# Self-attention of a four-part transformer kernel: the rows of heads 4 to 15 are placed by DMA transfers instead of selection matmuls, and the lead-in is rearranged

## The chip, the core and the metric

The kernel runs on one core of a Trainium2 chip, as one launch. The metric is the device time of that launch in microseconds. The core's engines are named as in the profile: PE multiplies matrices (PEld is its weight load), DVE is the vector engine, ACT the activation engine, POOL the general engine, and SP a sequencer that here only issues DMA transfers.

## What is computed

Four blocks run one after the other on `x` (4 batches, 1024 tokens, width 256). The first is a mixture of experts; it takes the first 645 us and isn't touched. The other three are transformer blocks with 16 heads of width 16. Two of them hold self-attention over all 1024 tokens, and it is these that matter here:

```python
def mha(x, ctx, wq, bq, wk, bk, wv, bv, wo, bo, mask=None):
    q = (x @ wq + bq).reshape(Bq, Nq, H, HD)          # H = 16, HD = 16, Nq = Nk = 1024
    k = (ctx @ wk + bk).reshape(Bq, Nk, H, HD)
    v = (ctx @ wv + bv).reshape(Bq, Nk, H, HD)
    scores = jnp.einsum('bqhd,bkhd->bhqk', q, k) / np.sqrt(HD)
    ...
    attn = jax.nn.softmax(scores.astype(jnp.float32), axis=-1)
    out = jnp.einsum('bhqk,bkhd->bqhd', attn, v).reshape(Bq, Nq, D)
    return out @ wo + bo
# per batch, in this order: L1 self-attention, L1 cross-attention (77 keys), L1 MLP,
# L2 self-attention, L2 cross-attention, L2 MLP, L3 cross-attention
```

## The kernel before

**Stages.** After the experts, a loop over the 4 batches runs seven modules: L1sa, L1ca, L1mlp, L2sa, L2ca, L2mlp, L3ca. So there are 8 self-attentions, 12 cross-attentions and 8 MLPs. `pass_schedule` writes out one list of steps for a batch, and each engine walks that list in order and does its share of each step; semaphores join the engines. The order of the list is therefore the order of every engine's queue.

**Stacks.** A score needs about single-precision accuracy from a fast one-pass format, so q and k are split into a high and a low part, and a head's scores are one product over 64 rows: `qs` holds q's high part twice and its low part once, `ks` matches them, and one more row of `qs` carries the row maximum that softmax subtracts. Two heads (a pair) lie in one stack, at partitions 0 and 64; there are 8 pairs, and a group is two pairs, that is four heads. The lead-in is the stretch from the transposes of the normalised tokens (step T) to the first scores:

- `P` (L1056): projection of q or k for half of the columns (c) and half of the tokens (n), four matmuls of one profile row; ACT evicts it twice (L1421 high part, L1424 whole), POOL subtracts to get the low part (L1937).
- `K` (L1076): for each pair two matmuls with a selection matrix `sel` put high and low rows in their places in PSUM, and one eviction on ACT (L1439, L1447) or DVE (L1779) writes the stack. A self-attention has 32 such stacks: 8 pairs, q and k, two halves of the tokens. With lower case letters in the step the two matmuls take 32 rows and four pairs run at a time in the array, with capitals they take all 128.
- `V` (L1066): the values, four steps.
- `A` (L1102): two matmuls of scores with queries on the partitions, only to find each row's maximum, which DVE reduces (L1791). There are 128 of these per self-attention, 16 for each of 4 groups and 2 token halves. After the first 16 DVE joins the halves (`both`, L1803), PE transposes (`M`, L1131), ACT copies, and four SP transfers put the maxima into `qs` (L669). For later halves SP sends the maxima in four small transfers after each block of tokens (L655).
- Then 64 **units** (group, token half, key block) follow: `S`, four score matmuls, whose exponentials ACT takes (L1470), and `PV`, the product with the values two units later. Two or three of the remaining `A` are put into each unit as long as there are any. 20 `A` stand ahead of the first unit.

**Queues.** SP issues, in the order of the list, the maxima, the sums, outputs and weights of finished groups (L678 to L695). The MLP's weights of 1 MB each go to `slot` 2 and 3: for L1 at the start of a batch (L636, L637), for L2 after the MLP of L1 (L709 to L712). `qh`, `ql`, `kh`, `kl` share their memory with the buffers of the exponentials (`probs`).

**Cross-attention** has 8 units, each with S (two matmuls of a pair of heads, twice), PV, DVE's copy of the output (`O`, L1823) and PE's transposes of it (`OT`, L1184) a unit later. **The MLP** transposes both token halves (T), splits them (ACT L1264, L1266; POOL L1854) and runs 8 `up` steps per half.

## Time and profile before

| | us |
|---|---|
| time, median of 3 runs | 3690.08 |
| lowest and highest of them | 3686.56, 3706.23 |
| the profiled execution's own time | 3701.89 |
| its span, first to last instruction | 3700.1 |
| experts, up to the first transposes of L1sa | 645 |
| one L2sa, transposes to last exponential | 213 |

The profiled execution is 11.8 us above the median of the runs, and 1.8 us of it lie outside the span. The page gives busy time by engine, then groups of instructions by source line; the timeline gives instructions in order of time, neighbours of one kind merged, with the idle time ahead of them and what ended it.

### The profile page before, as it was taken

What the parts mean: (1) busy time and instruction counts of PE and PEld (TensorE: products, weight loads), DVE (VectorE), ACT (ScalarE), POOL (GpSimd) and SP (SyncE); (2) the same over time, 40 slices, a digit from 0 to 9 for tenths busy, and PEclk for the clock granted to TensorE, in tenths of its full rate; (3) what the DMA queues carried; (4) which work ended last, traced back from release to release, by engine and by line L of the source; (5) the groups of instructions that cost most, each with busy time, mean ns of one, the idle gap of its engine ahead of it and who ended that gap; (6) DMA issues with size and microseconds to landing.
All of it is one profiled execution on the core that took longest, in us unless ns stands there. A gap on an engine that the chain in (4) does not pass through costs nothing.

```text
span 3700.1 us, 60840 instructions
## 1 busy us (share of the span) xinstructions
PE 3394.4 (92%) x22433; PEld 2000.9 (54%) x22433; DVE 2223.0 (60%) x3645; ACT 2302.2 (62%) x3983; POOL 871.0 (24%) x578
## 2 busy tenths in 40 slices
PE   8999998999899898998998889989998899899988
PEld 6767766444643564446444744455446444564465
DVE  2323324794397556953794559746955488549654
ACT  2333332787578555875786457865875578658764
POOL 0322322103400431015103420052024200340061
PEclk8989989999999999999999999999999999999999
DMA  5011012110100001110010010100100101000100
GB/s 184 1 36 35 2 36 63 32 16 26 39 8 14 13 13 57 14 30 31 13 16 15 12 57 11 22 26 26 14 19 13 58 7 26 24 28 11 22 13 13
DMA packets 226988, 101.25 MB, mean 27 GB/s; under 512 B 159951, under 2 KB 210322, under 8 KB 226582
## 3 DMA queue, kind: packets, MB, share of 16 engines
q1 hardware_dynamic: 201734, 77.21, 8.4%
q10 hardware_dynamic: 24976, 20.15, 1.8%
q8 instruction: 196, 3.21, 0.4%
q14 instruction: 82, 0.67, 0.1%
HBM read 79.31 MB, written 9.96 MB: 24 GB/s over the span
## 4 chain that ended last, share of the span: by engine, by line
PE 79%; DVE 12%; ACT 5%; issue 2%; POOL 1%; DMA 0%; SPq 0%; ACTq 0%; DVEq 0%; POOLq 0%
PE ps L736 76%; DVE mxh L1791 4%; PE ps L1184 2%; DVE ctxk L1740 2%; DVE ow L1823 1%; ACT probs L1470 1%; DVE tok L1526 1%; PE ps L1045 1%; DVE small L1510 1%; DVE x L1757 1%; DVE mx L1788 1%; POOL small L1847 1%; ACT qs L1439 1%; ACT whole L1424 1%; ACT hT L1256 1%
## 5 line engine op out<-in xcount | busy, mean ns | idle before, releaser
L1470 ACT ACTIVATE probs<-ps 128x512 f32<-128x512 f32 (+1 forms) x2176 | 1220.4, 639 | 222.3 <-PE ps L736 169.7
L1791 DVE TENSOR_REDUCE mxh<-ps 128x2 f32<-128x1024 f32 x1024 | 1232.1, 1220 | 101.2 <-PE ps L736 96.3
L736 PE MATMUL ps<-probs,v 128*32 128x256 f32 (+2 forms) x8064 | 732.8, 435 | 9.7 <-ACT probs L1470 6.3
L736 PE MATMUL ps<-ks,qs 64*128 64x512 f32 x2048 | 502.4, 491 | 51.5 <-DVE mxh L1791 23.3
L736 PEld LDWEIGHTS ps<-ks,qs 64*128 64x128 f32 x2048 | 193.0, 183 | 445.8 <-issue 347.7
L736 PE MATMUL ps<-qs,ks 64*128 64x512 f32 x2048 | 425.5, 413 | 4.0 <-DVE mxh L1791 3.0
L1911 POOL TENSOR_TENSOR hT<-hT,tok 128x512 f32<-128x512 f32 (+1 forms) x32 | 40.9, 1279 | 1221.1 <-DMA tok<-weights_of_outputs 1221.1
L736 PEld LDWEIGHTS ps<-probs,v 128*32 128x32 f32 (+1 forms) x8064 | 160.0, 107 | 302.7 <-ACT probs L1470 249.1
L736 PEld LDWEIGHTS ps<-qs,ks 64*128 64x128 f32 x2048 | 244.0, 184 | 127.6 <-ACT probs L1470 105.9
L1788 DVE TENSOR_REDUCE mx<-ps 128x4 f32<-128x312 f32 x384 | 166.3, 477 | 150.9 <-PE ps L736 147.4
L736 PE MATMUL ps<-hT,slot 128*128 128x512 f32 x448 | 235.5, 659 | 21.2 <-issue 8.5
L1439 ACT ACTIVATE qs<-ps,cols 128x512 fp32r<-128x512 f32 x288 | 180.4, 688 | 106.4 <-PE ps L736 106.0
L736 PE MATMUL ps<-slot,hT 128*128 128x256 f32 x896 | 217.6, 388 | 9.3 <-ACT hT L1485 9.3
L1847 POOL TENSOR_TENSOR small<-small 128x4 f32<-128x4 f32 x66 | 67.8, 1028 | 654.9 <-DVE small L1520 654.9
L1877 POOL TENSOR_TENSOR hidl<-hid,hidh 128x512 fp32r<-128x512 f32 x96 | 125.5, 1309 | 356.6 <-ACT hid L1348 356.4
L1757 DVE TENSOR_TENSOR x<-x,ps 128x512 f32<-128x512 f32 x80 | 54.9, 686 | 238.2 <-PE ps L736 238.2
L736 PEld LDWEIGHTS ps<-slot,hT 128*128 128x128 f32 x896 | 164.1, 190 | 60.0 <-issue 29.3
L1937 POOL TENSOR_TENSOR ql<-whole,qh 128x512 fp32r<-128x512 f32 x80 | 101.9, 1274 | 280.2 <-ACT whole L1424 280.2
L1345 ACT ACTIVATE hidh<-ps,cols 128x512 fp32r<-128x512 f32 x96 | 66.2, 689 | 162.6 <-PE ps L736 162.5
L1919 POOL TENSOR_TENSOR hidl<-hid,hidh 128x512 fp32r<-128x512 f32 x128 | 161.5, 1295 | 7.1 <-ACT hid L1494 5.8
L1045 PE MATMUL ps<-ident,tok 128*128 128x128 f32 x448 | 76.9, 310 | 80.4 <-DVE tok L1526 62.4
L736 PEld LDWEIGHTS ps<-kz,qs 128*128 128x128 f32 x768 | 123.1, 213 | 46.0 <-issue 17.6
(226 smaller groups left out, 5893.9 us busy)
## 6 DMA issues: line engine op xcount, KB each, us to landing
qs<-mx SPq DMA_DIRECT2D x896, 0.5 KB, 2.0
slot<-in_L_w SPq DMA_DIRECT2D x8, 1024.0 KB, 10.0
slot<-in_L_fc_w SPq DMA_DIRECT2D x8, 1024.0 KB, 5.2
hT<-ow SPq DMA_DIRECT2D x48, 128.0 KB, 2.7
tok<-weights_of_outputs SPq DMA_DIRECT2D x192, 32.0 KB, 1.9
xin<-in_x ACTq DMA_DIRECT2D x5, 1024.0 KB, 5.9
x_after_block<-x ACTq DMA_DIRECT2D x20, 256.0 KB, 2.3
xin<-x_after_block SPq DMA_DIRECT2D x5, 1024.0 KB, 5.5
```

Source lines behind the costliest of these rows:

```text
L736: return pe.matmul(out, lhsT, rhs, start=start, stop=stop)
L1045: ins = pe.transpose(ps[:, b, i * P:(i + 1) * P], tok[:, t, c * P:(c + 1) * P], ident[:])
L1184: ins = pe.transpose(ps[:, a, i * P:(i + 1) * P], ow[:, o:o + P], ident[:])
L1439: ins = act.activation(qs[:, pair, n * HALF:(n + 1) * HALF], ps[:, b, :], ACT.Identity, bias=qs_rows)
L1470: ins = act.activation(dst, src, ACT.Exp, scale=SCALE)
L1757: dve.tensor_tensor(xx, xx, src, ALU.add).then_inc(dve_done, M.add(dve_done, (tag, "x", t2)))
L1788: dve.tensor_reduce(mx[:, z, t, j0:j0 + GH], ps[:, a, 0:GH * SP_].rearrange("p (j s) -> p j s", s=SP_), AX.X, ALU.max, negate=True).then_i ...
L1791: dve.tensor_reduce(mxh[:, z, t, j // 2, j % 2, :], ps[:, a:a + 2, :], AX.X, ALU.max, negate=True).then_inc(dve_done, M.add(dve_done, name))
L1847: pool.tensor_tensor(rstd[:, tt], ve[:, tt], nhalf[:, tt], ALU.pow).then_inc(pool_done, M.add(pool_done, (tag, "rstd", h)))
L1877: pool.tensor_tensor(hidl0[:, (E * n + e) % 2, m % 4, :], hid0[:, m % 4, :], hidh0[:, (E * n + e) % 2, m % 4, :].bitcast(F32), ALU.subtrac ...
L1919: pool.tensor_tensor(hidl[:, n, m, :], hid[:, n, m, :], hidh[:, n, m, :].bitcast(F32), ALU.subtract).then_inc(pool_done, M.add(pool_done, ...
L1937: pool.tensor_tensor(lo[:, c, part], whole[:, whole_of(name)[0], 0:kn], hi[:, c, part].bitcast(F32), ALU.subtract).then_inc(pool_done, M.a ...
```

## The change

**Stacks by transfer.** Only the stacks of pairs 0 and 1 (group 0) are still made by selection matmuls: `K` steps with `dd--`, `aa--`. For group 1 (heads 4 to 7) and groups 2 and 3 (heads 8 to 15) SP copies the high and low parts straight from where P left them to their rows in `qs` and `ks` (`send_heads`). The weights' columns are permuted on the way in (`heads_apart`) so that 16 rows of one head of each pair lie at a stride of two partitions. A self-attention gets 28 such transfers: for group 1 twelve of 16 partitions by 2 pairs by 1024 numbers (128 KB each) and two of ones, all issued in the lead-in ("X", 1); for groups 2 and 3 twelve of 256 KB and two of ones, one in each of units 1 to 14 ("X", 2), each behind a wait for the exponentials of the unit before. The stacks have 48 rows for `A` and 49 for `S` instead of 64.

**Waits.** `A` of group 1 waits for `group_moved`, of groups 2 and 3 for `heads_moved`; ACT waits for `group_moved` ahead of unit 2, since the parts of the first columns lie in the third and fourth `probs` buffers. The parts of the last columns lie in slots 2 and 3, so the MLP's weights come later, in 8 pieces of 256 KB in units 17, 19, ... 31 ("X", 3).

**Order of the lead-in.** The first 16 `A` take key half 0 of both pairs for all blocks, then key half 1; projections, the two remaining `K` of pair 0 and 1, and V 0 to 2 stand between them. Only V 3 is left in the units.

**Elsewhere.** In cross-attention OT moves from ahead of PV to behind the second S of the unit. In the MLP's lead T of the second half moves behind the first two `up`; POOL's power for that half moves behind the first half's split; ACT takes high and whole of one block after the other.

```diff
         put(tag, ("T", 0), *[("load",)] * first, ("P", "q", 0, 0), ("P", "k", 0, 0), ("N", 1), ("T", 1), ("P", "q", 1, 0),
-            ("K", "dddd", "q", 0, 0), ("K", "aaaa", "k", 0, 0), ("P", "k", 0, 1), ("P", "q", 0, 1), ("V", 0), ("K", "ddaa", "k", 0, 1), *[("mask",)] * first)
+            ("K", "dd--", "q", 0, 0), ("K", "aa--", "k", 0, 0), *[("mask",)] * first)
...
-        beside = ([("P", "k", 1, 0)] + halves("q", 0, 1) + [("P", "q", 1, 1)] + halves("k", 1, 0) + [("P", "k", 1, 1)]
-                  + [w for k in halves("q", 1, 0, "A") + halves("q", 1, 1, "A") for w in (k, None)] + halves("k", 1, 1, "A"))
+        beside = {2: [("P", "k", 0, 1)], 4: [("P", "q", 0, 1)], 6: [pair_of("k", 1)],
+                  8: [("X", 1, which, e) for e in range(2) for which in "qk"] + [("P", "k", 1, 0)],
+                  10: [pair_of("q", 1), ("V", 0)], 12: [("P", "q", 1, 1)], 17: [("P", "k", 1, 1), ("add",)], 18: [("V", 1)], 20: [("V", 2)]}
+        paced = [("X", 2, which, e, i) for e in range(2) for which in "qk" for i in range(4 if which == "k" else 3)]
+        paced = {1 + i: [step] for i, step in enumerate(paced)}
+        for i in range(8):
+            paced[17 + 2 * i] = [("X", 3, i // 4, i % 4)]
...
-            if u < 3:
-                put(tag, ("V", u + 1))
+            if u == 0:
+                put(tag, ("V", 3))
...
-            if u > lag:
-                put(tag, ("OT",) + units[u - lag - 1][:2])
             if u >= lag:
                 put(tag, ("PV",) + units[u - lag], ("O",) + units[u - lag][:2])
             if u < len(units):
                 put(tag, ("S",) + units[u] + (2,), *last[4 * u + 2:4 * u + 4])
+            if u > lag:
+                put(tag, ("OT",) + units[u - lag - 1][:2])
...
-        put(follow, ("T", 0), ("N", 1), ("T", 1), *[("up", 0, m) for m in range(FM)])
+        put(follow, ("T", 0), ("N", 1), ("up", 0, 0), ("up", 0, 1), ("T", 1), *[("up", 0, m) for m in range(2, FM)])
...
+        def heads_of(tag, which, part, e):
+            c, first = (0, P // 2) if part == 1 else (1, 0)
+            dst, pairs = (qs, ks)[which == "k"], slice(PAIRS // KC // 2, PAIRS // KC) if part == 1 else slice(PAIRS // KC, PAIRS)
+            steady = [(ks[stacked(e, MAXROW, MAXROW + 1), pairs, :].bitcast(F32), ones[0:(pairs.stop - pairs.start) * N // 32, :])] * (which == "k")
+            return steady + [(dst[stacked(e, row, row + HD), pairs, :].bitcast(F32), tile[first + e:P:2, :].bitcast(F32))
+                             for tile, rows_at in zip(parts_of(tag, which, c), PLACES[which]) for row in rows_at]
...
+                def send_heads(tag, part, which, e, only=None):
+                    moved, c = group_moved if part == 1 else heads_moved, part - 1
+                    for n in range(NH):
+                        sp.wait_ge(pool_done, upto(pool_done, (tag, "P", which, c, n)))
...
+                            if g > 1:
+                                unit = sum(k[:2] == (tag, "S") for k in PASS[:PASS.index((tag, kind, g, n, *rest))]) // GH - 1
+                                sp.wait_ge(act_done, upto(act_done, (tag, "S", *UNITS[tag][unit - 1][2:5], GH - 1)))
...
+                            if g == 1:
+                                pe.wait_ge(group_moved, upto(group_moved, (tag, 1)))
+                            elif g > 1:
+                                pe.wait_ge(heads_moved, upto(heads_moved, (tag, 2)))
...
+                        if not cross and (u, j) == (PROBS_KEPT, 0):
+                            act.wait_ge(group_moved, upto(group_moved, (tag, 1)))
```

PE in the lead-in of an L2sa, behind the last projection ahead of the stacks: `sel` marks selection matmuls, `ks,qs` is an `A`, `hT,slot` a projection, `slot,hT` a V. Before:

```order
L736 MATMUL ps<-qh,sel 128x512 x4
L736 MATMUL ps<-ql,sel 128x512 x4
L736 MATMUL ps<-kh,sel 128x512 x4
L736 MATMUL ps<-kl,sel 128x512 x4
L736 MATMUL ps<-hT,slot_100 128x512 x4
L736 MATMUL ps<-slot_100,hT 128x256 x4
L736 MATMUL ps<-kh,sel 128x512 x4
L736 MATMUL ps<-kl,sel 128x512 x4
L736 MATMUL ps<-ks,qs 128x512 x2
```

The same place now:

```order
L803 MATMUL ps<-q0h,sel 128x512 x2
L803 MATMUL ps<-q0l,sel 128x512 x2
L803 MATMUL ps<-k0h,sel 128x512 x2
L803 MATMUL ps<-k0l,sel 128x512 x2
L803 MATMUL ps<-ks,qs 128x512 x4
L803 MATMUL ps<-hT,slot_108 128x512 x2
L803 MATMUL ps<-ks,qs 128x512 x4
L803 MATMUL ps<-hT,slot_108 128x512 x2
```

Two projections, a V and 16 of 24 selection matmuls no longer stand ahead of the first `A`.

PE in the units of an L1ca: `qs,kz` are scores (two matmuls a step), `ident,ow` is OT, `probs,v` is PV. Before:

```order
L1184 MATMUL ps<-ident,ow 128x128 x4
L736 MATMUL ps<-probs,v 32x512 x4
L736 MATMUL ps<-qs,kz 77x512 x4
L1184 MATMUL ps<-ident,ow 128x128 x4
L736 MATMUL ps<-probs,v 32x512 x4
```

Now:

```order
L803 MATMUL ps<-probs,v 32x512 x4
L803 MATMUL ps<-qs,kz 77x512 x2
L1258 MATMUL ps<-ident,ow 128x128 x4
L803 MATMUL ps<-qs,kz 77x512 x2
L803 MATMUL ps<-probs,v 32x512 x4
```

OT stands between the two scores instead of right ahead of PV.

SP in the first L1sa, from the load of the last weights to the first sums: `qs<-mrow` are the first maxima, `qs<-mx` later ones. Before:

```order
L636 DMA slot_102<-in_L_w 128x2x1024
L637 DMA slot_103<-in_L_w 128x8x256
L669 DMA qs<-mrow 1x4x128 x4
L655 DMA qs<-mx 1x128x1 x24
L678 DMA sums<-ow 32x1x16 x4
```

Now (the part of the first head of each pair is left out, it reads like the second):

```order
L706 DMA qs<-q0h 16x2x1024 x2
L706 DMA qs<-q0l 16x2x1024
L706 DMA ks<-ones 1x64x32
L706 DMA ks<-k0h 16x2x1024 x2
L706 DMA ks<-k0l 16x2x1024
L740 DMA qs<-mrow 1x4x128 x4
L693 DMA qs<-mx 1x128x1 x8
L706 DMA qs<-q1h 16x4x1024
L693 DMA qs<-mx 1x128x1 x4
L706 DMA qs<-q1h 16x4x1024
L706 DMA qs<-q1l 16x4x1024
L693 DMA qs<-mx 1x128x1 x4
```

The two weight loads are gone from here; 14 transfers of stacks stand ahead of the first maxima, 14 more among the later ones.

## Rows read from the trace of the kernel before

**Rows 1.** Page, head of part 1 and one group of part 5.

```profile
span 3700.1 us, 60840 instructions
PE 3394.4 (92%) x22433; PEld 2000.9 (54%) x22433; DVE 2223.0 (60%) x3645; ACT 2302.2 (62%) x3983; POOL 871.0 (24%) x578
...
L1791 DVE TENSOR_REDUCE mxh<-ps 128x2 f32<-128x1024 f32 x1024 | 1232.1, 1220 | 101.2 <-PE ps L736 96.3
```

**Rows 2.** Busy time by stretch, one L2sa and the head of an MLP.

```profile
core 0: us, PE busy (x) PEld busy (x) DVE busy (x) ACT busy (x) POOL busy (x), PEclk, DMA share, GB/s
988.80:1007.20 18.40, 15.18 (x70) 8.07 (x68) 7.50 (x19) 13.31 (x21) 7.38 (x6) 1.00 0.26 78
1007.20:1030.70 23.50, 22.27 (x82) 10.25 (x82) 18.84 (x16) 14.25 (x24) 8.37 (x4) 1.00 0.00 1
...
1035.20:1052.50 17.30, 14.73 (x96) 8.52 (x96) 13.11 (x15) 9.75 (x19) 0.00 (x0) 1.00 0.05 1
1052.50:1110.00 57.50, 57.27 (x554) 24.20 (x552) 56.46 (x60) 50.74 (x96) 0.00 (x0) 1.00 0.11 12
```

**Rows 3.** Timeline, lead-in of the first L2sa: start, us, engine, line, idle before.

```profile
995.45 1.88 PE L736 MATMUL ps<-hT,slot 128*128 128x512 f32 x4
...
997.26 0.51 PE L736 MATMUL ps<-qh,sel 32*128 32x512 f32 x4
...
1003.10 1.89 PE L736 MATMUL ps<-slot,hT 128*128 128x256 f32 x8
...
1007.24 0.50 PE L736 MATMUL ps<-ks,qs 64*128 64x512 f32 x2 [1.58 <-DVE ks L1779]
...
1007.77 1.22 DVE L1791 TENSOR_REDUCE mxh<-ps 128x2 f32<-128x1024 f32 x1 [0.69 <-PE ps L736]
```

**Rows 4.** Timeline, same lead-in, from the joined maxima to the first score.

```profile
1030.72 0.19 DVE L1803 TENSOR_TENSOR mx<-mxh 128x16 f32<-128x16 f32 x1
...
1031.65 2.45 SPq L669 DMA_DIRECT2D qs<-mrow  x4
...
1035.17 0.56 PE L736 MATMUL ps<-qs,ks 64*128 64x512 f32 x2 [0.49 <-DVE mxh L1791]
```

**Rows 5.** Page, part 6: DMA issues, KB each, median us to landing.

```profile
qs<-mx SPq DMA_DIRECT2D x896, 0.5 KB, 2.0
slot<-in_L_w SPq DMA_DIRECT2D x8, 1024.0 KB, 10.0
hT<-ow SPq DMA_DIRECT2D x48, 128.0 KB, 2.7
tok<-weights_of_outputs SPq DMA_DIRECT2D x192, 32.0 KB, 1.9
```

**Rows 6.** Timeline, units of the first L1ca and its end.

```profile
913.10 0.69 PE L736 MATMUL ps<-qs,kz 64*77 64x512 f32 x4
913.24 0.69 DVE L1823 COPY ow<-ps 128x512 f32<-128x512 f32 x1 [0.31 <-PE ps L736]
913.60 2.11 ACT L1468 ACTIVATE probs<-ps,mcolb 77x1024 f32<-77x1024 f32 x2 [0.41 <-PE ps L736]
914.08 0.63 PE L1184 MATMUL ps<-ident,ow 128*128 128x128 f32 x4 [0.28 <-DVE ow L1823]
914.63 1.06 PE L736 MATMUL ps<-probs,v 77*32 77x512 f32 x8
...
926.85 0.63 PE L1184 MATMUL ps<-ident,ow 128*128 128x128 f32 x4 [1.44 <-DVE ow L1823]
```

**Rows 7.** Timeline, head of the first MLP.

```profile
938.39 2.54 POOL L1854 TENSOR_TENSOR hTl<-whole,hTh 128x512 fp32r<-128x512 f32 x2
938.46 3.26 DVE L1526 TENSOR_SCALAR tok<-x,small 128x256 f32<-128x256 f32 x4 [1.12 <-POOL small L1847]
...
941.13 1.98 PE L1045 MATMUL ps<-ident,tok 128*128 128x128 f32 x7 [0.73 <-DVE tok L1526]
...
942.76 0.78 PE L736 MATMUL ps<-hTh,W1h 128*128 128x512 f32 x1
```

More of the change, by code:

```diff
@@ L166, in more @@
                 taken += 1
-        first_slot = GH * TPH
-        for i in range(first_slot):
-            more(i + 1)
-            put(tag, *[w for w in beside[i:i + 1] if w])
-        more(first_slot + 1)
-        put(tag, *beside[first_slot:], ("add",))
-        lead = first_slot + 4
-        more(lead)
+        lead = GH * TPH + 4
+        for i in range(1, lead + 1):
+            more(i)
+            put(tag, *beside.get(i, []))
         lag = 2
@@ L334, in constant_rows, with heads_apart @@
     return out
+def heads_apart(a, blocks):
+    import numpy as np
+    columns = np.arange(a.shape[-1])
+    for block in range(blocks):
+        for first, heads in ((P // 2, GH), (P, 2 * GH)):
+            at = block * D + first
+            columns[at:at + heads * HD] = at + np.arange(heads * HD).reshape(heads, HD).T.ravel()
+    return a[..., columns]
 def selections():
@@ L343, in selections @@
         out[2 * HD * pp, NSEL, [MASKROW, STACK + MASKROW]] = 1.0
-    for which, places in (("q", ((0, 16), (48,))), ("k", ((0, 48), (16,)))):
+    for which, places in PLACES.items():
         for part in range(2):
@@ L407, in build @@
         assert at[0] <= r2_end
+        kept = {(which, 0): [place(f"{which}0{part}", [P, N], F32R, offset=r2 + 4 * (PROBS_KEPT * GH * HALF + (2 * i + k) * N))
+                             for k, part in enumerate("hl")] for i, which in enumerate("qk")}
         at[0] = r2
@@ L446, in build @@
         hTl0 = place("hTl0", [P, KC, N], F32R, offset=at[0])
+        kept.update({(which, 1): [place(f"{which}1{part}", [P, N], F32R, offset=at[0] + 4 * (2 * 2048 + (2 * i + k) * N))
+                                  for k, part in enumerate("hl")] for i, which in enumerate("qk")})
         slot = [place(f"slot{i}", [P, 2048]) for i in range(4)]
@@ L657, in send_maxima @@
                                      ).then_inc(landed, M.add(landed, (tag, j - GH + 2) if t == TPH - 1 else None, LOADED))
-                def send_outputs(tag):
-                    for _, kind, g, n, *rest in [k for k in PASS if k[0] == tag and k[1] in ("both", "M", "O", "R", "W")]:
+                def send_heads(tag, part, which, e, only=None):
+                    moved, c = group_moved if part == 1 else heads_moved, part - 1
+                    for n in range(NH):
+                        sp.wait_ge(pool_done, upto(pool_done, (tag, "P", which, c, n)))
+                    transfers = heads_of(tag, which, part, e)
+                    for i, (dst, src) in enumerate(transfers):
+                        if only in (None, i):
+                            end = (tag, part) if (which, e, i) == ("k", 1, len(transfers) - 1) else None
+                            sp.dma_start(dst, src).then_inc(moved, M.add(moved, end, LOADED))
@@ new lines, in send_outputs @@
+                def send_outputs(tag):
+                    for _, kind, g, n, *rest in [k for k in PASS if k[0] == tag and k[1] in ("both", "M", "O", "R", "W", "X")]:
+                        if kind == "X":
+                            if g > 1:
+                                unit = sum(k[:2] == (tag, "S") for k in PASS[:PASS.index((tag, kind, g, n, *rest))]) // GH - 1
+                                sp.wait_ge(act_done, upto(act_done, (tag, "S", *UNITS[tag][unit - 1][2:5], GH - 1)))
+                            if g == 3:
+                                load_block(tag, n, *rest)
+                            else:
+                                send_heads(tag, g, n, *rest)
+                            continue
@@ L1032, in _ @@
                         pe.wait_ge(SLOT_OF[tag], upto(SLOT_OF[tag], LAST_LOAD[tag]))
-                    if kind in ("begin", "load", "mask", "N", "add", "O", "R", "W", "Q", "both", "zero", "context", "out", "split"):
+                    if kind in ("begin", "load", "mask", "N", "add", "O", "R", "W", "Q", "both", "zero", "context", "out", "split", "X"):
                         continue
@@ L1531, in _ @@
             dve.memset(zero, 0.0)
+            dve.memset(ones[:], 1.0)
             dve.wait_ge(constants_loaded, 6 * LOADED)
@@ L1980 @@
         arrays[n] = given(n)
+    for n, which in (("L1_sa_wq", 1), ("L1_sa_wk", 1), ("L2_qkv_w", 2)):
+        arrays[n] = heads_apart(arrays[n], which)
     arrays = {n: np.ascontiguousarray(a) for n, a in arrays.items()}
```

92 lines of the change are left out of this document (58 added, 34 removed).

## The prediction, as put on record before the changed kernel ran

> **What bounds the kernel now.** I read the page's busy shares first: PE is busy 92% of the span of 3700.1 us, but ACT and DVE only about 60% [rows 1]. Such a mean joins the experts with the attention, so I then took busy time by stretch for one L2sa. From the fifth unit on (the stretch of 57.5 us) PE works 57.27, DVE 56.46 and ACT 50.74 us: PE and DVE are both full, and nothing that the change takes out stands there [rows 2]. A unit has two `A`, each with one reduce of 1.22 us [rows 1], which is 2.44 us of the 2.47 us period (57.5 us over 23.3 units). So the steady units should not move. The reader is to see that the other stretches have room. Ahead of the first `A` DVE works 7.50 of 18.4 us; during the first sixteen reduces PE is the full engine (22.27 of 23.5 us) and DVE waits (18.84 busy); in the first four units neither is full (14.73 and 13.11 of 17.3) [rows 2]. An `A` done earlier is one fewer in front of the end, since DVE reduces all 128 of them one after the other. What counts in a self-attention is therefore when DVE's stream of reduces begins and how many holes it has until it is continuous.
>
> **Self-attention, ahead of the first reduce.** The transposes of this L2sa begin at 988.82, the first reduce at 1007.77 [rows 3], 18.95 us in. Of what stands between on PE the change moves away two projections of 1.88 us (3.7), V 0 of 1.89, and 16 of 24 selection matmuls; four of those in the 32-row form take 0.51 us, so four such rows make 2.0 us. PE's idle 1.58 us ahead of the first `A`, where it waits for DVE to evict `ks`, should also go, since there are two evictions in place of six [rows 3]. That is 9.2 us. The last eviction still takes its 0.7 us and its two semaphores, so I expect some 1.4 us of waiting to stay: 7.8 us earlier. Ends: 5 us, if the whole wait comes back and the projections' own evictions hold up the first stacks; 9.2, if none does.
>
> **The sixteen reduces** take 22.95 us from 1007.77 to 1030.72 [rows 3, 4]. DVE works 18.84 of them [rows 2]. PE still has to do there sixteen `A` of 0.50 [rows 3] to 0.63 us, four projections (7.5 us), eight selection matmuls (2 us) and V 0 (1.9): 19.4 to 21.5 us. I take 21.2, which is 1.75 us less; the ends are a gain of 4.1 (DVE without a hole) and none. So the sixteenth reduce ends 9.6 us earlier.
>
> **From there to the first score** runs the joining on DVE, M, ACT's copy, four DMA issues of 2.45 us and their landing: 4.45 us from 1030.72 to 1035.17 [rows 4]. It stays, but V 1 and V 2 now stand ahead of the first score on PE, some 1 us of which shows: the score comes 8.5 us earlier. **The first four units** take 17.3 us [rows 2], three of them with a V (about 1.9 us of PE [rows 3]). Now only one has a V, but they hold three `A` each, so DVE needs 12 x 1.22 = 14.6 us [rows 1], and I leave 2.1 us for holes: 16.7, a gain of 0.6. **Sum for a self-attention: 7.8 + 1.75 - 1 + 0.6 = 9.1 us**, times 8 is 73. Ends: 5 and 13 us (40 and 104). The engines freed later (ACT and DVE make 24 fewer evictions, most of them within the first 20 `A`) gain nothing in the steady units by the argument above.
>
> **What the transfers cost.** The first twelve go into SP's queue ahead of the first maxima. An issue of this kind takes 0.61 us (2.45 for four) [rows 4], 14 of them 8.6 us, issued from about 19.5 us in (behind the last wait for POOL's low part) to 28; the maxima are ready to be issued at about 33 us, so the issues are covered. The data is 12 x 128 KB. No row has this size into 16 partitions. The nearest is 32 KB into 16 partitions, 1.9 us, no more than the 2.0 us of half a KB, and 128 KB into 128 partitions, 2.7 us; 1024 KB take 10.0 us in the slowest group, which is 105 GB/s [rows 5]. By 0.7 us each above the fixed part the twelve take 9 us and are issue-bound; by 105 GB/s they take 15 us, and the maxima, queued behind them, land 1.5 us late. I take 0.5 us per self-attention, 4 us; ends 0 and 20 us.
>
> A rule speaks against this. The Trainium skill, "SBUF — State Buffer", section "Door 1: The DMA port swizzle", says that a transfer's rate depends on how many of 16 ports its partitions reach; a range of 16 aligned partitions reaches four, and the page measured 104 GB/s for that at 1 MiB. No row here shows such a range above 32 KB. By that rate the sum would be some 8 us smaller than mine (first maxima 1.5 us late in each of eight), which is inside the range.
>
> Groups 2 and 3 move 3 MB from unit 1 (about 42 us in) and are first wanted at unit 20 (about 94 us): 52 us, so 60 GB/s is enough. Their issues ride in SP's queue at one per unit, beside 112 small issues of maxima in 52 units (896 in 8 [rows 5]), 2.2 per unit. That is 3.2 x 0.61 = 1.95 us [rows 4] of a 2.47 us unit: it fits. New waits: PE ahead of `A` of groups 1 and 2, where it would hold up everything behind it; ACT ahead of unit 2; SP ahead of each part-2 transfer, for the unit before, with the next maxima behind it. By the times above the first three are over when they are reached, the last follows ACT by design. MLP weights in 8 pieces go out in units 17 to 31 and are wanted over 80 us later: nothing.
>
> **Cross-attention (12).** ACT works 2.11 us per unit and is idle 0.41; the copy on DVE (0.69, after 0.31 of waiting for PE), OT (0.63, after 0.28 of waiting for the copy) and PV (1.06) follow each other in a ring: OT must end before the next PV [rows 6]. OT behind the second score breaks it, and a unit falls to PE's own work, 1.06 + 0.69 + 0.63 = 2.38 at most and some 2.28 with the overlaps of neighbours, against 2.52. The units of the first token half wait for other things, so I count four units, 1.0 us, and most of the tail's 1.44 us of waiting ahead of an OT [rows 6]: 2.3 us, times 12 is 28. Ends: 0 and 2.9 (35).
>
> **MLP (8).** At its head POOL splits the first half from 938.39 behind its power for the second, 1.12 us of which DVE shows as waiting; beside the split DVE's four copies take 3.26 us, the second half's transposes follow them, and the first `up` starts at 942.76 [rows 7]. Now the split comes about 1.0 us earlier, and the first `up` needs it alone: 937.4 + 2.54 + 0.3 = 940.2, 2.5 us earlier. The transposes, eight of them, cost about 1.0 us between later `up`: 1.6 us, times 8 is 13. Ends: 0 and 2.6 (21).
>
> **Sum:** 73 - 4 + 28 + 13 = 110 us. The profiled execution (3701.89 us) would become 3592; it lies 11.8 us above the median, and the median of 3690.08 becomes **3580**.
>
> **Rivals.**
> (a) *The lead-in's gain is half used up*: PE, fuller now, waits for projections' evictions between the first `A`, since ACT evicts each of the four projections twice there while it works 14.25 of 23.5 us already [rows 2]. For it: the projections now stand between `A` whose PSUM they share. Against: 24 evictions are gone from ACT and DVE. 37 us less, 3617.
> (b) *The new orders in cross-attention and MLP are worth nothing*, because the first half's maxima and ACT set the units: 41 us less, 3621.
> (c) *SP's queue overfills in units 1 to 14*: if an issue of 16 x 4 rows takes twice as long as one of the maxima (1.2 us), a unit needs 2.5 of 2.47 us; the wait for the exponentials of the unit before adds to that. At worst each of 14 puts 0.6 us on the maxima's path, 8.4 us in eight, 67 us less: 3647. Against: maxima have some units of slack.
> (d) *Slower: transfers into 16 partitions are slow.* At a rate of 50 GB/s group 1 (1.57 MB) takes 31.5 us from 19.5, so the first maxima, queued behind it, come at 51 instead of 33: 17.7 us late; groups 2 and 3 take 63 us where there are 52: 10 us more. Of these 27.7 us per self-attention the whole gain (110 over eight) pays 13.8; 13.9 times 8 is 111 us lost: 3801. The sign turns at about 58 GB/s (13.3 us on the first wait and 1 on the second). Against: 105 GB/s is the slowest that a large transfer shows, and 32 KB into 16 partitions cost nothing extra [rows 5].
> (e) *The transfers run at 105 GB/s*, the slowest that a large one shows [rows 5]: the first maxima come 1.5 us late in each self-attention in place of 0.5: 3588, a part of the main case. The rule on ports of the Trainium skill ("SBUF — State Buffer", "Door 1: The DMA port swizzle") would give the same.
>
> **How the numbers follow.** Main case, with (e) in it, 0.62 ((e) by itself 0.25); (a) 0.17, (b) 0.07, (c) 0.07, (d) 0.05; 0.02 remain for gains above all ends. The main case's terms at their ends give 3690 - 160 = 3530 and 3690 - 20 = 3670, which don't meet together; 3540 to 3620 holds most of it and (a). To have 8 in 10 the range reaches over (a) and (b) to 3635. What a measurement can tell from no change is about 0.5%, 18.5 us: faster means under 3671.6, which all but (d) and bad mixtures of (a), (b) and (c) give: 0.90. Same 0.05, slower 0.05, which is (d).
>
> **What would show it.** Right: first reduce 10 to 13 us after the transposes (18.95 now); sixteen reduces in 20 to 22 us; first score about 38 us in (46.35 now); unit period still 2.47; no PE idle time put down to transfers of `qs` or `ks` at the first `A` of groups 1 and 2, and none of ACT's at unit 2; cross units of about 2.3 us; first `up` 2.5 us earlier. (a) shows as holes of PE between the first `A`, put down to ACT; (c) as scores waiting for maxima in units 5 to 20; (d) as the first score late behind the transfers of group 1. The prediction is wrong if the steady units change length, for instance because the transfers or the 48-row stacks change what an `A` costs on PE.

## The result, and the profile after

The changed kernel takes 3660.13 us (median of 18 runs, 3630.31 to 3688.77) against 3695.28 us (18 runs) before, a ratio of 0.9912 (95% interval 0.9888 to 0.9937). The ratio compares means and leaves out two of the changed kernel's runs, 3685.41 and 3688.77 us, that count as slow; with all 18 it is 0.9920. It is faster, by 33 us of the 110 forecast: 3660 lies above the range's end of 3635. Its runs spread twice as wide as those of the kernel before, and by and large they order by the granted clock: 3630.31 us at a mean of 0.948, 3652.35 at 0.941, 3675.77 at 0.933.

The profiled execution (3652.35 us) splits as follows; each figure is a sum over the stages of that kind, from the first transposes of one to those of the next.

| | forecast | from trace to trace |
|---|---|---|
| 8 self-attentions | -73, +4 for transfers | -16.3 |
| 12 cross-attentions | -28 | -28.9 |
| 8 MLPs | -13 | -2.6 |
| experts (untouched) | 0 | -1.7 |
| span | -110 | -49.5 (3700.1 to 3650.6) |

Inside the eight self-attentions the first score comes 68.4 us earlier in all (383.5 to 315.2 us from the transposes), and the stretch from there to the last exponential takes 52 us longer (1334.1 to 1386.1). The experts, which no kernel here changes, take 630 to 632 us in six of the 17 traces of this case and 641 to 646 in the others; two spans can differ by 15 us through them alone, so stages are compared below where a span would mislead.

The page's head and the reduce group, as in [rows 1]:

```profile
span 3650.6 us, 60177 instructions
PE 3380.2 (93%) x22049; PEld 1970.3 (54%) x22049; DVE 2187.3 (60%) x3614; ACT 2198.2 (60%) x3823; POOL 870.8 (24%) x578
...
L1868 DVE TENSOR_REDUCE mxh<-ps 128x2 f32<-128x1024 f32 x1024 | 1230.0, 1219 | 138.2 <-PE ps L803 133.6
```

ACT lost 104 us of work (2302.2 to 2198.2), and PE only 14, although 384 matmuls are gone. The reason is in busy time by stretch, here from one L2sa (transposes at 1735.6) and, in the last row, from the first L1sa; columns as in [rows 2], PEclk third from the right:

```profile
core 0: us, PE busy (x) PEld busy (x) DVE busy (x) ACT busy (x) POOL busy (x), PEclk, DMA share, GB/s
1746.60:1767.40 20.80, 18.75 (x70) 8.20 (x70) 18.58 (x16) 8.25 (x14) 5.27 (x5) 1.00 0.57 75
...
1773.20:1779.90 6.70, 4.83 (x22) 2.74 (x21) 3.48 (x4) 5.21 (x9) 1.26 (x1) 1.00 0.02 0
1779.90:1786.60 6.70, 5.55 (x29) 2.10 (x28) 5.89 (x7) 2.16 (x5) 0.00 (x0) 0.53 0.14 16
1786.60:1791.40 4.80, 4.80 (x34) 1.73 (x26) 2.56 (x4) 2.23 (x5) 0.00 (x0) 0.50 0.18 34
1795.20:1850.00 54.80, 53.08 (x508) 22.26 (x504) 50.97 (x56) 46.37 (x87) 0.00 (x0) 1.00 0.44 73
702.20:740.00 37.80, 37.80 (x218) 12.32 (x210) 22.34 (x24) 19.61 (x37) 0.00 (x0) 0.51 0.39 61
```

Some 45 us into the self-attention the granted clock of PE goes from 1.00 to 0.50 (2.4 to 1.2 GHz), and in the first L1sa it stays there until 739. At 0.50 PE has no idle time at all (37.80 of 37.80 us) and a unit takes 4.3 us in place of 2.47. In the kernel before the same stretches all show 1.00 [rows 2].

I took the clock in windows of 1 us from the first exponential to the last and counted a window of clock g as 2(1 - g) us at the lower level. In the units the eight self-attentions have, in order, 47.8, 13.7, 17.1, 13.7, 23.9, 13.6, 23.9 and 13.7 us, 167 us in all; the kernel before has none there (between the transposes and the first score it has 31 us, the changed kernel 48). The same count is given for each experiment below as "low clock".

### The profile page after: what moved, and what is told of

Its sections match the earlier page's. It is cut to its first block, busy times and chain, and to the rows that moved or that the text cites. A ratio compares the mean times of both kernels' runs of the same rounds, so it can differ in the third digit from the quotient of the medians.

```text
span 3650.6 us, 60177 instructions
## 1 busy us (share of the span) xinstructions
PE 3380.2 (93%) x22049; PEld 1970.3 (54%) x22049; DVE 2187.3 (60%) x3614; ACT 2198.2 (60%) x3823; POOL 870.8 (24%) x578
## 4 chain that ended last, share of the span: by engine, by line
PE 80%; DVE 9%; ACT 6%; POOL 2%; issue 2%; DMA 1%; SPq 0%; ACTq 0%; DVEq 0%
PE ps L803 76%; DVE mxh L1868 3%; DVE ctxk L1817 2%; PE ps L1258 2%; ACT probs L1546 1%; PE ps L1115 1%; DVE x L1834 1%; POOL hidl L1998 1%; DVE small L1586 1%; ACT qs L1513 1%; POOL hTl L1931 1%; DVE mx L1865 1%; DVE tok L1602 1%; ACT probs L1544 1%; PE ps L1269 1%
## 5 line engine op out<-in xcount | busy, mean ns | idle before, releaser
L803 PE MATMUL ps<-probs,v 128*32 128x256 f32 (+2 forms) x8064 | 762.0, 451 | 11.6 <-ACT probs L1546 6.3
L803 PE MATMUL ps<-ks,qs 48*128 48x512 f32 x2048 | 518.8, 512 | 37.4 <-DVE mxh L1868 16.0
L803 PE MATMUL ps<-qs,ks 49*128 49x512 f32 x2048 | 445.7, 430 | 5.8 <-ACT probs L1546 4.7
L803 PEld LDWEIGHTS ps<-ks,qs 48*128 48x128 f32 x2048 | 200.4, 193 | 451.1 <-issue 337.0
L803 PEld LDWEIGHTS ps<-qs,ks 49*128 49x128 f32 x2048 | 253.2, 194 | 137.4 <-ACT probs L1546 117.8
L1513 ACT ACTIVATE qs<-ps,cols 128x512 fp32r<-128x512 f32 x208 | 130.3, 687 | 79.6 <-PE ps L803 79.1
L803 PEld LDWEIGHTS ps<-hT,slot 128*128 128x128 f32 x448 | 84.4, 205 | 124.1 <-issue 97.3
L803 PE MATMUL ps<-W2h,hidh 128*128 128x256 f32 x512 | 145.8, 285 | 0.0
L803 PE MATMUL ps<-W2h,hidl 128*128 128x256 f32 x512 | 145.6, 284 | 0.0
```

The source lines that it names most:

```text
L803: return pe.matmul(out, lhsT, rhs, start=start, stop=stop)
L1513: ins = act.activation(qs[:, pair, n * HALF:(n + 1) * HALF], ps[:, b, :], ACT.Identity, bias=qs_rows)
```

## The experiments

**Theory C** at the outset: PE idles in the first units (4.83 of 6.70 us), the clock falls, and the units that follow are slow. **Rival X**: the transfers beside the units bring it down or hold them up.

### Where V stands

**e1**: V 1 to 3 back in the units.

```diff
-                  10: [pair_of("q", 1), ("V", 0)], 12: [("P", "q", 1, 1)], 17: [("P", "k", 1, 1), ("add",)], 18: [("V", 1)], 20: [("V", 2)]}
+                  10: [pair_of("q", 1), ("V", 0)], 12: [("P", "q", 1, 1)], 17: [("P", "k", 1, 1), ("add",)]}
...
-            if u == 0:
-                put(tag, ("V", 3))
+            if u < 3:
+                put(tag, ("V", u + 1))
```

> The changed kernel with V 1 to 3 back in units 0 to 2, as in the kernel before; all else as changed. Theory C (clock): in the changed kernel PE idles in the first units (works 4.83 of 6.7 us) and the granted clock then falls to 0.5 for 14 to 48 us in every self-attention; with a V of 1.9 us in each of three units PE works some 85%, as before the change, and the clock stays at 1.0 in the units. The first score comes 1 to 2 us earlier, the first four units take about 17 us, and a self-attention about 204 us in L2sa (208 now). Time about 3615. Rival X (the transfers bring the clock down or hold the units up, whatever PE does): the clock falls as now, about 3660 to 3670.

3641.66 us, ratio 0.9859 (0.9822 to 0.9897): by the medians faster than the changed kernel (the intervals just overlap), though less than expected. Low clock 38.1, 7.2, 3.4, 8.8, 3.4, 7.0, 7.1, 3.4 us. The falls that are left stand elsewhere. Without V ahead of the first score PE waits there for the maxima (2.99 us, timeline of the first L2sa). In the first L1sa 34 of the 38 us begin where PE waits 1.28 us ahead of a score, behind a block of maxima whose issues took SP 4.21 us in place of 2.4 (last two rows). The profile puts that wait down to DVE; that the late maxima are behind it is inferred from the order in time. This execution was the slowest of the four (3657.79 us), so the others may not have that fall.

```profile
1031.68 0.50 PE L803 MATMUL ps<-ks,qs 48*128 48x512 f32 x2
...
1036.90 0.86 PE L803 MATMUL ps<-qs,ks 49*128 49x512 f32 x2 [2.99 <-DMA qs<-mrow]
1037.69 3.78 PE L803 MATMUL ps<-slot,hT 128*128 128x256 f32 x8
...
749.07 4.21 SPq L693 DMA_DIRECT2D qs<-mx  x4
...
754.76 0.86 PE L803 MATMUL ps<-qs,ks 49*128 49x512 f32 x2 [1.28 <-DVE mxh L1868]
```

The V right behind the wait of 2.99 us takes 3.78 us, where a V in the kernel before takes 1.89 [rows 3].

**e3**: the kernel before, with V 1 and V 2 moved ahead of the first score and nothing else.

```diff
-        more(lead)
+        more(lead - 2)
+        put(tag, ("V", 1))
+        more(lead)
+        put(tag, ("V", 2))
...
-            if u < 3:
-                put(tag, ("V", u + 1))
+            if u == 0:
+                put(tag, ("V", 3))
```

> The kernel before with only V 1 and V 2 moved ahead of the first score, as the change has them; no transfers of stacks, no other order. Theory C: PE idles in units 0 to 2 here too and the clock falls to 0.5 some 50 us in, for over 10 us in most self-attentions: 3700 to 3760, slower than before. Rival X: no fall without the transfers; units 0 to 3 get 2 to 4 us shorter and the score 2 us later: 3680 to 3695.

3707.87 us, 1.0041 (1.0026 to 1.0056): slower, and the low clock is 10.2 us in each of the eight. By its trace the self-attentions take 29 us longer: 16 because the first score comes 2 us later, 12 between the first score and the last exponential, although two V fewer stand there. So the fall needs no transfer; rival X is out as its cause. But 10.2 us is less than any of the changed kernel's.

**e2** (first diff): filling the gap with work that nobody needs, and **e4** (second): one V fewer in the lead-in.

```diff
-                            for e in range(2):
+                            for e in list(range(2)) * (2 if (g, n) == (0, 1) and t in (1, 2) else 1):
                                 r = stacked(e, 0, MAXROW)
                                 ins = mm(ps[:, a + e, :], qs[r, pair, tt], ks[r, pair, i * HALF:(i + 1) * HALF])
```

```diff
-                  10: [pair_of("q", 1), ("V", 0)], 12: [("P", "q", 1, 1)], 17: [("P", "k", 1, 1), ("add",)], 18: [("V", 1)], 20: [("V", 2)]}
+                  10: [pair_of("q", 1), ("V", 0)], 12: [("P", "q", 1, 1)], 17: [("P", "k", 1, 1), ("add",)], 18: [("V", 1)]}
...
-            if u == 0:
-                put(tag, ("V", 3))
+            if u < 2:
+                put(tag, ("V", u + 2))
```

> The changed kernel in which eight A of units 0 to 2 multiply twice into the same place (the result is the same), about 4 us of PE work that nobody needs. Theory C: PE idles less, the clock doesn't fall or falls in fewer self-attentions, and the kernel with more work is faster than the changed one: 3605 to 3630. Rival X: more work and the same fall, 3660 to 3690.

> The changed kernel with V 1 in the lead-in and V 2 and V 3 in units 0 and 1. Theory C: PE has 15.6 us of work in four units where DVE has 14.6, so they balance; the clock holds, the four units take about 16 us, and this is the fastest of the four: about 3605. If one V less is enough for a fall, 3630 to 3660 with falls in some of the eight. Rival X: as now, 3660.

Neither came out as expected: e2 3681.87 us, 0.9967 (0.9945 to 0.9989), low clock 13.7 to 47.8 us; e4 3677.74, 0.9958 (0.9937 to 0.9978), low clock 6.8 to 37.5. An L2sa of e2, ahead of the fall and in it:

```profile
1788.80:1797.30 8.50, 6.86 (x35) 4.50 (x35) 4.62 (x6) 5.37 (x9) 3.09 (x1) 1.00 0.02 1
1797.70:1821.00 23.30, 22.62 (x121) 8.63 (x122) 15.31 (x16) 9.63 (x19) 0.00 (x0) 0.50 0.31 47
```

PE was busy 0.81 of the time ahead of the fall (0.72 in the changed kernel), and the clock went down all the same, for longer. Idle time as the profile counts it, theory C in its first form, isn't the whole cause.

### How many rows the products take

Among the things that the changed kernel has and e3 doesn't are stacks of 48 and 49 rows. **e5** gives the kernel before these rows and nothing else, **e6** does so to e3 (**rival R**).

```diff
-MAXROW = 32
-MASKROW = 33
+MAXROW = 48
+MASKROW = 49
...
-    for which, places in (("q", ((0, 16), (48,))), ("k", ((0, 48), (16,)))):
+    for which, places in (("q", ((0, 16), (32,))), ("k", ((0, 32), (16,)))):
...
-                                r = stacked(e, 0, STACK)
+                                r = stacked(e, 0, MAXROW)
...
-                            r = stacked(h % 2, 0, STACK)
+                            r = stacked(h % 2, 0, MAXROW + 1)
```

> The kernel before with the stacks laid out as in the changed kernel: the same values in 48 and 49 rows, and A and S multiply over those in place of 64. No transfers, no other order. Rival R (the narrower products): the fewer rows make the clock harder to hold or to win back, which shows here or in e6. Theory C says nothing of rows: no fall in the units, same time as before, 3685 to 3700.

> The kernel of e3_before_v_ahead with 48 and 49 rows. There the clock fell for 10.2 us in each of eight self-attentions; in the changed kernel for 13.6 to 47.8. Rival R: with fewer rows the fall lasts as long as in the changed kernel, 14 to 48 us and unevenly, and the time is 3730 to 3770. Rival X (transfers beside the units lengthen it): 10.2 us again in all, 3708.

e5: 3709.0 us, 1.0039 (1.002 to 1.0059), low clock 0 to 6.8 us: the rows alone bring short falls, and from the first exponential to the last the eight take 14 us longer in all (1329.9 to 1344.1). e6: 3768.32 us, 1.0219 (1.0183 to 1.0256), low clock 23.9 us in each of the eight. Busy time by stretch in the same self-attention, first e3, then e6:

```profile
1800.30:1806.80 6.50, 4.74 (x21) 3.20 (x22) 3.20 (x4) 5.02 (x10) 0.00 (x0) 0.97 0.02 0
1806.80:1815.80 9.00, 7.72 (x35) 2.71 (x33) 6.37 (x8) 3.15 (x6) 0.00 (x0) 0.50 0.06 0
1816.80:1850.00 33.20, 32.75 (x320) 13.86 (x316) 32.21 (x36) 28.34 (x53) 0.00 (x0) 1.00 0.10 10
```

```profile
1825.60:1832.10 6.50, 4.70 (x21) 3.18 (x22) 3.17 (x4) 5.02 (x10) 0.00 (x0) 0.97 0.01 0
1832.10:1841.10 9.00, 7.71 (x35) 2.76 (x33) 6.35 (x8) 3.19 (x7) 0.00 (x0) 0.50 0.06 0
1841.10:1854.80 13.70, 13.70 (x80) 4.67 (x82) 8.94 (x10) 6.54 (x13) 0.00 (x0) 0.50 0.05 2
1856.40:1876.00 19.60, 19.52 (x190) 8.23 (x192) 19.10 (x21) 17.35 (x33) 0.00 (x0) 1.00 0.09 9
```

The two first rows are alike in both: same work, same idle time, same fall. Then the clock of e3 is back, and that of e6 stays down 13.7 us longer, with PE busy for all of them. The rows of A and S cost nothing at full clock (a pair of A takes 0.50 us with 48 rows, first row of e1's fence, as with 64 [rows 3]); here they decide how long a fall lasts. The medians of these two kernels are 60 us apart, the self-attentions of their traces 49 (the experts account for 12 more). From the first exponential to the last, 43 us (1334.4 to 1377.8) go with 109 us more of low clock, 0.40 for each.

**e8**: the changed kernel with 64 rows (zeros sent into the rows that it leaves out), **e9**: the same in e4.

```diff
+            first_zero = MAXROW + (which == "k")
+            zeros = sel[0:4 * (STACK - first_zero), 0:NSEL, :].rearrange("p (a b) m -> p a (b m)", b=4)[:, 0:pairs.stop - pairs.start, 2 * P:4 * P]
+            steady = steady + [(dst[stacked(e, first_zero, STACK), pairs, :].bitcast(F32), zeros.bitcast(F32))]
...
-                                r = stacked(e, 0, MAXROW)
+                                r = stacked(e, 0, STACK)
```

> The changed kernel with 64 rows in A and S, as in the kernel before: eight more transfers per self-attention put zeros in the rows that the change left out (the result is the same); order and V as in the changed kernel. Theory R (the fall comes from PE's idle units, and the 48 and 49 rows make it last): the clock still falls some 45 us in, but for 10.2 us as in e3, not for 13.6 to 47.8; time 3610 to 3630, if the added transfers don't hold up the first maxima by over 2 us. Rival X (the transfers beside the units lengthen the fall): with more transfers it is as long as before or longer, 3660 and up.

> The kernel of e4_two_v (V 1 ahead of the first score, V 2 and V 3 in units 0 and 1) with 64 rows as in e8. Theory R: there PE had gaps that were enough for falls of 6.8 to 37.5 us; with 64 rows they are 0 to 10 us; 3600 to 3615, the fastest so far. Rival X: 3675 as e4.

The first fall came out as theory R said: 10.2 us or less in all eight of e8. The times didn't: e8 3737.89 us, 1.0118 (1.0092 to 1.0145), e9 3750.69, 1.0165 (1.0127 to 1.0202). With eight transfers more, four of them in the units, the last is issued in unit 18 in place of 14; group 2's first A waits for them, PE waits for maxima too, and a fall stands beside each of the two waits (low clock 20.5 to 27.3 us per self-attention). PE's waits in an L2sa of e8, by what ended them (us, times, longest):

```profile
PE ps L806 <- DMA ks<-k1l: 8.2, 1, 8.2
PE ps L806 <- DMA qs<-mx: 3.8, 1, 3.8
```

**e14**: 64 rows where they cost no transfer, in group 0, whose stacks selection matmuls still write with zeros; **e15**: the same in e1.

```diff
-                                r = stacked(e, 0, MAXROW)
+                                r = stacked(e, 0, MAXROW if g else STACK)
...
-                            r = stacked(h % 2, 0, MAXROW + 1)
+                            r = stacked(h % 2, 0, MAXROW + 1 if g else STACK)
```

> The changed kernel in which A and S of group 0, whose stacks selection matmuls still make with zeros in all rows left, take 64 rows; those of the transferred groups keep 48 and 49. No transfer is added (as e8 had to), order and V as changed. Rival R: the fall of 13.6 to 47.8 us per self-attention gets shorter, towards 10 us, since scores up to unit 15 and A up to unit 3 are group 0's; 3630 to 3645. If rows don't count: 3660.

> e1_three_v (V 1 to 3 in units 0 to 2) with 64 rows for group 0 as in e14. Both of what the runs before found, with no transfer added: falls of 0 to 7 us in the units, first four units about 20 us with the gap of 3 us for the maxima; 3615 to 3640, the fastest. If rows don't count: 3642 as e1.

e14: **3621.66 us**, 0.9805 (0.978 to 0.9829), the fastest of all and faster than the changed kernel, whose interval begins at 0.9888. e15: 3629.67, 0.9818 (0.9792 to 0.9844). Low clock 13.7, 10.2, 10.2, 10.2, 6.8, 10.2, 6.8, 10.2 us in e14 (78 in all, 167 in the changed kernel), and 10.8, 3.1, 3.9, 3.4, 3.7, 3.4, 3.7, 10.2 in e15. Low clock isn't all that counts: e15 has 42 us of it and is no faster than e14, since two V more stand in its units and its first scores come no earlier (311 us from the transposes in all, as in e14). Units of an L2sa of e14, ahead of the fall, in it and after it:

```profile
1016.60:1023.40 6.80, 4.84 (x22) 2.75 (x21) 3.59 (x5) 5.34 (x10) 1.24 (x1) 1.00 0.03 3
1024.50:1033.50 9.00, 8.40 (x42) 3.30 (x44) 5.95 (x9) 3.26 (x6) 0.00 (x0) 0.50 0.17 30
1035.00:1048.00 13.00, 13.00 (x128) 5.62 (x132) 12.96 (x15) 11.13 (x22) 0.00 (x0) 1.00 0.56 81
```

The clock is back while the transfers are at their densest (DMA share 0.56). e14 has all the transfers of the changed kernel and differs from it in the rows alone, so the rows, not the transfers, had kept the clock down. Between the two, the stretches from the first exponential to the last differ by 31.5 us (1374.0 and 1342.5 us, summed over eight): the price of 89 us at the low clock, 0.35 us for each.

**e13**: as e2, with the added products over all 128 rows (**theory W**: rows filled, not time busy).

```diff
+                            for e in range(2 * ((g, n) == (0, 1) and t in (1, 2))):
+                                mm(ps[:, a + e, :], qs[:, pair, tt], ks[:, pair, i * HALF:(i + 1) * HALF])
                             for e in range(2):
                                 r = stacked(e, 0, MAXROW)
```

> As e2_a_twice, but the sixteen added products (ahead of the same eight A of units 0 to 2, into the same place, overwritten by them) take all 128 rows in place of 48. In e2 PE was busier (0.90 of the stretch) and the clock fell all the same, for 13.7 to 47.8 us; in e3 and e6 the same order fell for 10.2 us with 64 rows and 23.9 with 48 and 49. Theory W (not how long PE is busy but how many rows its products fill decides, so a V of 128 rows holds the clock and an A of 48 doesn't): falls vanish or get shorter than 14 us in most of the eight, and the kernel is faster than e2, 3610 to 3640. Theory C in its first form (busy time): as e2, 3670 to 3690.

Half an answer: 3681.6 us, 0.9976 (0.9953 to 1.0), as slow as e2; but three self-attentions have no low clock in the units (none of e2's is under 13.7 us), and the others 13.7 to 41.0. More rows seem to help to hold the clock (three of eight against none, in one trace of each), but the kernel with the added work is no faster. What exactly starts the fall stays open.

### The slack of the maxima, and the two small orders

**e12** fills the gap ahead of e1's first score with V 0 and sends the MLP's weights ten units later. **e11** evens out the A (V 1 in the lead-in, V 2 and 3 in units 0 and 1, two A fewer among the first units); **e10** is e11 with the two A ahead of the first score done three times.

```diff
-                  10: [pair_of("q", 1), ("V", 0)], 12: [("P", "q", 1, 1)], 17: [("P", "k", 1, 1), ("add",)]}
+                  10: [pair_of("q", 1)], 12: [("P", "q", 1, 1)], 17: [("P", "k", 1, 1), ("add",)], 18: [("V", 0)]}
...
-            paced[17 + 2 * i] = [("X", 3, i // 4, i % 4)]
+            paced[27 + 2 * i] = [("X", 3, i // 4, i % 4)]
```

```diff
+            if u < 2:
+                put(tag, ("V", u + 2))
+                more(lead + min(3 * (u + 1), 2 * (u + 1) + 2) - 1)
...
-                more(lead + min(3 * (u + 1), 2 * (u + 1) + 4))
+                more(lead + min(3 * (u + 1), 2 * (u + 1) + 2))
```

```diff
-                            for e in range(2):
+                            for e in list(range(2)) * (3 if (g, n, t) == (0, 1, 0) and j > 1 else 1):
```

> e1_three_v (V 1 to 3 in units 0 to 2) with V 0 moved from the sixteen A to behind M, where PE waited 3 us for the maxima, and the MLP's weights ten units later, away from the maxima of units 17 to 26. The gap falls to about 1 us and no fall stands at 35 to 41; no stall at unit 24. Theory W: falls in the units are 0 to 3.4 us; a self-attention takes 200 to 204 us in L2sa; 3595 to 3620, the fastest. If it is the transfers that bring the clock down, 3640 as e1.

> The changed kernel (48 and 49 rows) with V 1 in the lead-in, V 2 and V 3 in units 0 and 1 as in e4, two of these units' three A ahead of the second pair of scores, and two fewer A among units 0 to 3 (A go on two units longer). PE should wait less for DVE in units 0 to 2 (gaps of 1.2 us in e1 and of up to 3.7 of DVE). Theory: fewer gaps, fewer and later falls than e4: 3630 to 3655. If a gap ahead of the first score is enough for a fall, some 3675 as e4.

> e11_even_a in which the two A ahead of the first score multiply three times into the same place: 2 us of PE work that nobody needs, in the time in which PE waits for the maxima to land. Theory C: with this gap filled the clock has no reason to fall ahead of unit 0 and doesn't, so the kernel with more work is the faster: 3600 to 3630. If idle time has nothing to do with it, the same as e11 or up to 16 us slower.

e12 3642.04 us, 0.9869 (0.9833 to 0.9905), no better than e1: V 0 left a hole among the sixteen A, and falls of 3 us moved there. e11 3946.47, 1.0701, and e10 3913.99, 1.0598, both missed by 300 us. Two A fewer in the first units make each later block of maxima that much later, and PE then waits for them. PE's waits in the first L2sa of e11:

```profile
PE ps L804 <- DMA qs<-mx: 12.4, 3, 6.9
```

Three waits of up to 6.9 us are not the 34 us a self-attention that e11 loses against the changed kernel by the traces; the low clock, 54.6 to 92.2 us per self-attention where it was 13.6 to 47.8, accounts for most of the rest (50 us more each, some 17 to 20 us by 0.35 to 0.40, an estimate). The intervals of e10 and e11 overlap, so nothing is shown about the filled gap.

**e7**: the kernel before with only the changed orders of cross-attention and MLP.

```diff
-            if u > lag:
-                put(tag, ("OT",) + units[u - lag - 1][:2])
...
+            if u > lag:
+                put(tag, ("OT",) + units[u - lag - 1][:2])
...
-        put(follow, ("T", 0), ("N", 1), ("T", 1), *[("up", 0, m) for m in range(FM)])
+        put(follow, ("T", 0), ("N", 1), ("up", 0, 0), ("up", 0, 1), ("T", 1), *[("up", 0, m) for m in range(2, FM)])
```

> The kernel before with only the changed order of OT in cross-attention and of the MLP's lead (with POOL's power and ACT's order). By the stages of the changed kernel's trace, a cross-attention gives 2.4 us (29 in twelve) and an MLP 0.4 (3 in eight), since POOL's stream of subtractions ends as late as before: 3660 to 3665. By the terms of the prediction (28 and 13): 3650.

3669.18 us, 0.9936 (0.9916 to 0.9955), some 24 us (17 to 31): nearer to what the changed kernel's trace gave to these two (31.5) than to the 41 of the prediction. e7's own trace gives them 31.5 as well (25.8 and 5.7). Units of the first L1ca, PV to PV: first before, where it is 2.52 (the next PV stands at 914.63 [rows 6]), then in the changed kernel, 1.61 once and later 2.36:

```profile
912.11 1.06 PE L736 MATMUL ps<-probs,v 77*32 77x512 f32 x8
```

```profile
907.83 1.06 PE L803 MATMUL ps<-probs,v 77*32 77x512 f32 x8
909.44 1.06 PE L803 MATMUL ps<-probs,v 77*32 77x512 f32 x8
...
912.09 1.07 PE L803 MATMUL ps<-probs,v 77*32 77x512 f32 x8
...
914.45 1.07 PE L803 MATMUL ps<-probs,v 77*32 77x512 f32 x8
...
915.94 2.11 ACT L1544 ACTIVATE probs<-ps,mcolb 77x1024 f32<-77x1024 f32 x2 [0.24 <-PE ps L803]
...
928.30 0.63 PE L1258 MATMUL ps<-ident,ow 128*128 128x128 f32 x4 [0.67 <-DVE ow L1900]
```

## Why the prediction was wrong, step by step

**What held.** The lead-in is as forecast. In the L2sa shown the first reduce comes 11.0 us after the transposes (11.1 by the sum), the sixteen reduces take 20.8 us (21.2), and the first score comes 36.9 us in (37.9). Over all eight the first score comes 68.4 us earlier, where the sum has 7.8 + 1.75 - 1, about 8.5, in each and so 68: 62.9 up to the first reduce, 10.7 in the sixteen reduces, 5 given back behind them. Timeline:

```profile
1746.61 2.36 DVE L1868 TENSOR_REDUCE mxh<-ps 128x2 f32<-128x1024 f32 x2 [0.36 <-PE ps L803]
...
1768.78 2.57 SPq L740 DMA_DIRECT2D qs<-mrow  x4
...
1772.45 0.55 PE L803 MATMUL ps<-qs,ks 49*128 49x512 f32 x2
```

The first score stands right behind the V ahead of it (its weight load waits 0.33 us for the maxima), so the twelve transfers of group 1 cost nothing to speak of there; PE's waits for transfers into `qs` in it come to 1.0 us:

```profile
PE ps L803 <- DMA qs<-mx: 1.0, 2, 0.8
```

They weren't bound by their issues, though. From 1754 to 1768 the queue moved 114 GB/s, and a transfer of 128 KB in that train lands 3.4 us after its issue at the train's start and 6.5 at its end, so rival (e) had the rate about right and only the deadline wrong: they were issued early enough. The Trainium skill ("SBUF — State Buffer", "Door 1: The DMA port swizzle") states 104 GB/s into 16 partitions for 1 MiB; that row is near it. Rival (d) is out.

**What held in part by luck.** Cross-attention gave 28.9 us where the sum had 28, but not by its terms. The sum counts four units that get 0.25 us shorter and 1.3 us of the tail. In a typical cross-attention the distances from PV to PV were 2.53 five times, 3.73 and 3.36 us; they are 1.61, 2.40, 2.36, 2.35, 2.35, 3.50 and 3.31. The units give 0.13 to 0.18 each, the first one, which the sum left out, 0.92, and the tail's wait of 1.44 us ahead of OT is 0.67 (last row of the fence on e7) without an earlier end: 10.7 us behind the last PV in both kernels. That makes 1.9 of the 2.4 us; the rest lies ahead of the units, where low clock differs from one execution to the next.

**What failed: "So the steady units should not move".** That sentence reads the length of a unit from engines that run at one speed. The prediction named the right sign of its own failure (units that change length, for instance by the 48-row stacks) but put no price and no chance on it, and it counted the departure of V from the first units as a gain of 0.6 us. From the first score to the last exponential the eight self-attentions took 52 us longer, where the sum had 5 less and 4 for transfers. e3 shows that V's departure alone makes the clock fall in every self-attention and that stretch 12 us longer; e6 against e3 and e14 against the changed kernel show that the 48 and 49 rows, which the sum held to be free, make the fall last. At 0.35 to 0.40 us for each us of low clock (e14, e6) the 167 us cost 59 to 67 (an estimate); with them the self-attentions' 16.3 would be 75 to 83, so the low clock in the units is enough to account for what the term of 69 lacks.

**The MLP's term** was mis-sized: 13 forecast, 2.6 measured. The first `up` does come 2.4 us earlier behind the transposes in each of the eight (19.4 in all), and the second half's transposes cost 0.9 of it between later `up`, about as forecast. But from the first `up` on PE is without a hole in the first MLP, and its work there got slower: it now waits 3.63 us for POOL's split ahead of the first `up`, the clock is at 0.50 behind that wait, and in the first 5.3 us PE does 13 matmuls in place of 20. The first MLP, before:

```profile
942.70:948.00 5.30, 5.30 (x20) 4.30 (x20) 0.00 (x0) 5.20 (x8) 2.62 (x3) 0.76 0.01 3
...
1316.93 0.33 PE L1055 MATMUL ps<-ident,ctxk 77*128 77x77 f32 x2 [1.43 <-DVE ctxk L1740]
```

and after:

```profile
942.02 0.77 PE L803 MATMUL ps<-hTh,W1h 128*128 128x512 f32 x1 [3.63 <-POOL hTl L1931]
...
942.00:947.30 5.30, 5.28 (x13) 4.05 (x14) 1.39 (x4) 1.27 (x2) 1.84 (x2) 0.50 0.00 0
...
1310.46 0.32 PE L1125 MATMUL ps<-ident,ctxk 77*128 77x77 f32 x2 [2.53 <-DVE ctxk L1817]
```

POOL's subtractions, which the expectation of e7 names, hold nothing up: PE waits for none of them in the eight MLPs once `up` has begun. With the transposes, the stream of `up` takes 10.9 us longer over the eight. The last row of each fence is from the first L2mlp: there PE, now early, waits 2.5 us in place of 1.4 for DVE's work on the context of the next cross-attention, 4.4 us in four. A term for the first step of a chain is only worth what the chain's end gives.

**Rival (c)** was not what happened, but it was close: from 40 to 100 us behind the first score SP issues for 0.9 of the time in seven of the eight self-attentions (0.74 to 0.81 before), and e8, e10 and e11 show what a block of maxima or a transfer too late costs. Rival (a) didn't happen: the lead-in's gain is whole. Rival (b) is right for most of the MLP's 13 us and wrong for cross-attention.

## What to carry to other kernels

In this kernel, moving matmuls of full rows out of a stretch and cutting rows from the products that stay were not free, although the engine's time at full clock stayed the same: look at the granted clock of the stretch and of what follows it, and keep the rows where they cost nothing (e14, two lines, gave 38 us). A lead-in's gain should be priced up to the point at which the loop behind it is steady. Before a step's gain is counted, find the streams that it runs into on the way to the end of its stage. Where a sum comes out right, compare its terms too.

## What the runs showed of the hardware

The granted clock of PE fell with no wait longer than 1.2 us in the stretch ahead of it, and stayed at 0.50 for up to 48 us, in which PE was busy for 46.8 of 47.9 us (the first L1sa, 691.4 to 739.3). The Trainium skill ("TensorE: Matmul & The Clock Gate", "HAM oscillation — how this bites in real kernels") tells of a kernel that loses the clock in waits for DMA; here the falls in units 0 to 3 had no such wait, and being busy didn't by itself bring it back. How long it took hung on the rows of that work: 10.2 us with 64 and 23.9 with 48 and 49 in otherwise equal programs (e3, e6), in all eight self-attentions of one trace each. Why the changed kernel's own falls last so unevenly, 13.6 to 47.8 us, wasn't found.
